# A three-stage pair layer on 8 cores: the inverse roots of the projection's variances are computed by GpSimd instead of VectorE

**Profile.** The page is one execution under the profiler, slowest core; times in us unless marked ns, Lnnn a source line. Parts: engine busy times, 40 slices in busy tenths (PEclk is TensorE's granted clock), DMA queues, the critical chain, the costliest instruction groups (busy, mean ns, idle before and its releaser), DMA issues. The chain is left out here.

```text
span 1375.1 us, 20624 instructions; the slowest of 8 cores (1370.0 to 1375.1 us)
## 1 busy us (share of the span) xinstructions
PE 1099.5 (80%) x5489; PEld 821.8 (60%) x5489; DVE 1253.1 (91%) x2645; ACT 951.2 (69%) x1779; POOL 961.5 (70%) x901
## 2 busy tenths in 40 slices
PE   4999998999988899999967667675765764999893
PEld 2888886777767677777754334343343433767672
DVE  6777789999999999999949999999999996799998
ACT  1777788889888898888966546554554552466665
POOL 3767567778777777777768766677577564567774
PEclk8999999999999999999988877787787776999997
DMA  8577788988888998989769666776676645635532
GB/s 244 142 199 191 188 210 245 251 256 247 237 257 231 270 247 237 264 247 252 228 195 295 179 210 181 214 192 210 177 203 210 176 117 160 222 131 190 184 138 93
DMA packets 116896, 286.03 MB, mean 208 GB/s; under 512 B 8240, under 2 KB 82480, under 8 KB 107696
## 3 DMA queue, kind: packets, MB, share of 16 engines
q1 hardware_dynamic: 116784, 284.73, 71.5%
HBM read 180.88 MB, written 103.81 MB: 207 GB/s over the span
## 5 line engine op out<-in xcount | busy, mean ns | idle before, releaser
L661 POOL TENSOR_TENSOR gated_b<-linear,gate 128x512 f32<-128x512 f32 x192 | 247.6, 1290 | 126.3 <-ACT linear L602 115.2
L909 POOL TENSOR_TENSOR b_low<-incoming,b_high 128x384 fp32r<-128x384 f32 x128 | 162.8, 1280 | 131.4 <-ACT b_high L886 131.2
L943 PE MATMUL ps_x<-b_high,at_low 128*48 128x384 f32 x384 | 116.1, 422 | 157.8 <-DVE at_low L860 157.5
L643 POOL TENSOR_TENSOR zn<-incoming,rstd 128x384 f32<-128x384 f32 x252 | 205.0, 828 | 40.7 <-DVE rstd L476 40.7
L856 DVE TENSOR_TENSOR b_low<-incoming,b_high 128x384 fp32r<-128x384 f32 x256 | 230.5, 937 | 2.0 <-ACT b_high L886 2.0
L484 DVE TENSOR_TENSOR zt_low<-ps_zt,zt_high 128x512 fp32r<-128x512 f32 x288 | 196.8, 684 | 36.6 <-ACT zt_high L590 36.5
L450 DVE BATCH_NORM_STATS2 stats<-incoming 128x6 f32<-128x256 f32 x576 | 224.5, 424 | 3.6 <-DMA incoming<-z_all 3.6
L596 ACT ACTIVATE gate<-ps_gate,bgb_col 128x512 f32<-128x512 f32 x267 | 185.6, 695 | 39.2 <-PE ps_gate L715 32.3
L886 ACT ACTIVATE b_high<-incoming 128x1152 fp32r<-128x1152 f32 x128 | 144.8, 1158 | 66.5 <-PE ps_x L943 56.7
L590 ACT ACTIVATE zt_high<-ps_zt 128x512 fp32r<-128x512 f32 x288 | 173.4, 602 | 16.5 <-PE ps_zt L707 14.9
L707 PE MATMUL ps_zt<-identity,zn 128*128 128x128 f32 x1152 | 173.7, 274 | 9.4 <-POOL zn L655 9.4
(11 more groups left out here) (161 smaller groups left out, 2643.2 us busy)
## 6 DMA issues: line engine op xcount, KB each, us to landing
incoming<-z_all SPq DMA_DIRECT2D x144, 512.0 KB, 9.4
b_scratch<-gated_b SPq DMA_DIRECT2D x71, 1024.0 KB, 6.8
incoming<-b_scratch SPq DMA_DIRECT2D x122, 576.0 KB, 6.2
gate_scratch<-own_gates SPq DMA_DIRECT2D x36, 256.0 KB, 3.4
x_scratch<-x_out SPq DMA_DIRECT2D x64, 144.0 KB, 2.8
fxt<-x_scratch SPq DMA_DIRECT2D x12, 768.0 KB, 8.1
fgate<-gate_scratch SPq DMA_DIRECT2D x12, 768.0 KB, 9.5
fz<-z_rows SPq DMA_DIRECT2D x12, 768.0 KB, 10.5
```

The costliest lines, as they stand in the source:

```text
L643: pool.tensor_tensor(zn[g % zn_ring][:, NORM_ACT:GT], z_tiles(g)[:, NORM_ACT:GT], scale, ALU.mult)\
L661: pool.tensor_tensor(to, linear[of_pool(g) % linear_slots][:], gate[g % gate_slots][:], ALU.mult)\
L909: last = pool.tensor_tensor(b_low[d % split_ring][:, n], b_raw[d % B_RING][:, n], b_high[d % split_ring][:, n].bitcast(F32), ALU.subtract)
L943: last = pe.matmul(ps_x[(d // PAIR) % x_ring][0:R, d % PAIR, 0:L], left[d % split_ring][:, j], right[d % split_ring][:, j], start=k == 0, ...
```

**Starting point.**

- time, median of 3 runs: 1377.11 us (1375.53 to 1377.49)
- profiled execution, slowest core: 1375.1 us span (cores: 1370.0 to 1375.1 us)
- busy, whole span: PE 1099.5 us (80%), DVE 1253.1 (91%), ACT 951.2 (69%), POOL 961.5 (70%)
- HBM read, written: 180.88 MB, 103.81 MB: 207 GB/s over the span
- granted TensorE clock, mean of the slowest core: 0.910; 1.00 in each stretch from 60 to 700 us

**Reference program.**

```
z_n = layernorm(z, norm_g, norm_b)              # (x - mu) * rsqrt(var + 1e-5) * g + b
a = linear(z_n, Wa, ba) * sigmoid(linear(z_n, Wga, bga))
b = linear(z_n, Wb, bb) * sigmoid(linear(z_n, Wgb, bgb))
x = einsum('bijd,bjkd->bikd', a, b)
x = layernorm(x, normo_g, normo_b)
z = z + linear(x, Wo, bo) * sigmoid(linear(z_n, Wgo, bgo))
...                                             # second layer, token by token, layernorm at its end
```

**Change tried.** GpSimd computes the inverse roots. [...] They stand in front of GpSimd's work of five of each nine groups, ending in the group whose normalisation uses them first. VectorE no longer has root instructions between its others; it now waits, before it overwrites a batch's statistics, also for the roots made of them. The first batch's roots, which stood among VectorE's preparation of the weights, stand ahead of GpSimd's first normalisation.

```diff
+ROOT_GROUPS = 5
-FACTOR_STEPS = 2 + 3 * NEWTON_STEPS
+FACTOR_STEPS = 2 + 4 * NEWTON_STEPS
...
-                if t == 0 and g % STATS_G == 0 and s - STATS_RING < own_batches:
-                    wait_normed(dve, STATS_G * (s - STATS_RING + 1))
+                if t == 0 and g % STATS_G == 0:
+                    wait(dve, factor_steps, (s - STATS_RING + 1) * FACTOR_STEPS)
+                    if s - STATS_RING < own_batches:
+                        wait_normed(dve, STATS_G * (s - STATS_RING + 1))
...
-            def factor_step(s, n):
-                wait(dve, factor_steps, s * FACTOR_STEPS + n)
-                root = factors(s)
-                if n == 0:
-                    dve.wait_ge(measured, (s + 1) * STATS_G * (GT // 2))
-                    squares = stats[s % STATS_RING][:, :, 2:6:3]
-                    done = dve.tensor_scalar(variance[:].rearrange("p (m t) -> p m t", t=2), squares,
-                                             1.0 / D, EPS, ALU.mult, ALU.add)
-                elif n == 1:
-                    wait_normed(dve, STATS_G * (s - STATS_RING + 1))
-                    done = dve.tensor_scalar(root.bitcast(I32), variance[:].bitcast(I32), -0.5, RSQRT_BITS,
-                                             ALU.mult, ALU.add)
-                elif n % 3 == 2:
-                    done = dve.tensor_tensor(term[:], root, root, ALU.mult)
-                elif n % 3 == 0:
-                    done = dve.scalar_tensor_tensor(term[:], term[:], -0.5, variance[:], ALU.mult, ALU.mult)
-                else:
-                    done = dve.scalar_tensor_tensor(root, term[:], 1.5, root, ALU.add, ALU.mult)
-                done.then_inc(factor_steps, 1)
...
-            def prepare_split_and_factors():
+            def prepare_split():
...
             for g in range(groups):
...
-                factor_step_between(g, 0)
                 if g + STATS_AHEAD < groups:
                     measure_pair(g + STATS_AHEAD, 0)
-                factor_step_between(g, 1)
                 if g + STATS_AHEAD < groups:
                     measure_pair(g + STATS_AHEAD, 2)
-                factor_step_between(g, 2)
                 if g > GROUPS_OWN and not by_pool(g - 1):
                     apply_gate(g - 1)
-                factor_step_between(g, 3)
...
+            def factor_step(s, n):
+                wait(pool, factor_steps, s * FACTOR_STEPS + n)
+                root = factors(s)
+                if n == 0:
+                    pool.wait_ge(measured, (s + 1) * STATS_G * (GT // 2))
+                    squares = stats[s % STATS_RING][:, :, 2:6:3]
+                    done = pool.tensor_scalar(variance[:].rearrange("p (m t) -> p m t", t=2), squares,
+                                              1.0 / D, EPS, ALU.mult, ALU.add)
+                elif n == 1:
+                    wait(pool, normed_act, STATS_G * (s - STATS_RING + 1) - GROUPS_OWN)
+                    done = pool.tensor_scalar(root.bitcast(I32), variance[:].bitcast(I32), -0.5, RSQRT_BITS,
+                                              ALU.mult, ALU.add)
+                elif n % 4 == 2:
+                    done = pool.tensor_tensor(term[:], root, root, ALU.mult)
+                elif n % 4 == 3:
+                    done = pool.tensor_tensor(term[:], term[:], variance[:], ALU.mult)
+                elif n % 4 == 0:
+                    done = pool.tensor_scalar(term[:], term[:], -0.5, 1.5, ALU.mult, ALU.add)
+                else:
+                    done = pool.tensor_tensor(root, term[:], root, ALU.mult)
+                done.then_inc(factor_steps, 1)
+
+            def factor_steps_after(g):
+                s, k = divmod(g + STATS_AHEAD - STATS_G, STATS_G)
+                if 0 < s < stats_batches and k < ROOT_GROUPS:
+                    for n in range(FACTOR_STEPS * k // ROOT_GROUPS, FACTOR_STEPS * (k + 1) // ROOT_GROUPS):
+                        factor_step(s, n)
...
+            for n in range(FACTOR_STEPS):
+                factor_step(0, n)
             for g in range(NORM_AHEAD):
                 normalise_own(g)
             pool.wait_ge(weights_made, all_made)
             for g in range(groups):
+                factor_steps_after(g)
                 if g + NORM_AHEAD < GROUPS_OWN:
                     normalise_own(g + NORM_AHEAD)
```

More of the change, by code:

```diff
@@ L499, in gate_own @@
                                       ALU.mult).then_inc(own_gated, 1)
-            def prepare_split_and_factors():
+            def prepare_split():
                 dve.wait_ge(weights_multiplied, products)
                 for k, n in enumerate(bias_columns):
-                    factor_step(0, k)
                     dve.tensor_tensor(const[n][:], psum_col[:, k:k + 1], col[n][:], ALU.add).then_inc(weights_made, 1)
-                factor_step(0, 2)
                 dve.tensor_tensor(const["ble"][:], col["bl"][:], col["be"][:], ALU.add).then_inc(weights_made, 1)
-                factor_step(0, 3)
                 dve.tensor_scalar(const["br"][:], col["br"][:], float(L), None, ALU.mult).then_inc(weights_made, 1)
-                factor_step(0, 4)
                 dve.tensor_tensor(const["Wo"][:], scaled_wo, psum_wo, ALU.subtract).then_inc(weights_made, 1)
-                factor_step(0, 5)
                 dve.tensor_tensor(const["Wle"][:], raw["Wl"][:], raw["We"][:], ALU.add).then_inc(weights_made, 1)
-                for n in range(6, FACTOR_STEPS):
-                    factor_step(0, n)
                 dve.tensor_tensor(centred_own, scaled_own, psum_own, ALU.subtract).then_inc(weights_made, 1)
@@ L532, in prepare_low @@
                         .then_inc(weights_made, 1)
[L534 to L539, removed]
             prepare_scaled()
@@ L543, in _ @@
                 measure(g)
-            prepare_split_and_factors()
+            prepare_split()
             measure(STATS_G)
@@ L550, in _ @@
                 measure(g)
[L551 to L554, removed]
+            for g in range(2 * STATS_G, STATS_AHEAD):
                 measure(g)
```

**Predicted.** VectorE set nine groups at 18.96 us; with the roots moved, GpSimd would set them at 14.7 + 3.7 = 18.4 us. Saving 0.55 us times 28 batches, about 15 us, gave 1363 us, range 1338 to 1386.

**Effect.** Run time went up by 2.0%.

The changed kernel takes 1402.33 us (median of 4 runs, 1402.04 to 1402.48), beside 1376.32 us for the kernel before in the same comparison: a ratio of 1.0198, 95% interval 1.0178 to 1.0219. It is about 26 us slower; 15 us of gain were forecast. The profiled execution after is 1400.3 us long on its slowest core.

A forecast was written before the change was run, and what follows sets the result against it.

The forecast's parts named there:

- VectorE set the pace before, and its root instructions were the reason: 252 groups of b: VectorE, busy 18.23 of 18.96 us per nine groups, sets them; freed, they could fall to 16.5 us.
- Most of the root instructions' time on VectorE was not work: Projection's groups of b: five small root instructions on VectorE; one's 96 runs last 170 to 1248 ns for the same 36 columns.
- 14 steps cost GpSimd 3.7 us: GpSimd, per nine groups of b: nine products at 0.28 us and five one-input steps at 0.23 make 3.7 us.
- GpSimd becomes the engine that sets the pace and its waits close up: 252 groups of b: GpSimd needs 14.7 + 3.7 = 18.4 us per nine groups; its waits for ScalarE's copies should close up.
- The forecast's way to a slower kernel: Groups of b: dependent GpSimd step costs 0.35 us, nine groups take 0.6 us longer, kernel 1394 us; slower had chance 0.25.
- Nothing in the own groups and in the later stages: Core's own 36 groups, where TensorE is busy 97% of the time, and the two stages behind: no gain expected.

**Why the prediction was wrong.**

**The main cause.** The change made the roots a link in a circle of waits. GpSimd can start the 14 root steps of a batch only when VectorE has measured the batch's last tokens, one group of the loop before; it ends them 11.0 us later, between its other work; ScalarE can't go on until then, because its next instruction scales the first group with those roots; VectorE waits for what ScalarE makes behind that; and VectorE's measurement of the next batch's last tokens stands four groups further on, 8.9 us later. Those two and 0.2 us of handover make 20.1 us for nine groups, though GpSimd has only 18.8 us of work in them. Giving the measurement one more group of lead (18, not 17), with all else the same, brought nine groups to 18.76 us and the kernel from 1402.3 to 1370.6 us. Scaling with the roots of the batch before, which cuts the circle at ScalarE's wait, brought 1366.3 us in one run.

**VectorE set the pace before, and its root instructions were the reason: right.** With only the Newton steps left out of VectorE's roots the kernel took 1309.8 us, and nine groups 16.57 us; the prediction read 16.5 from four groups of transposes that nothing disturbed. That run also shortened the chain of roots that ScalarE and GpSimd wait for. What speaks for VectorE's work rather than the chain is that VectorE stood idle for only 12 us between 200 and 600 us of the kernel before.

**Most of the root instructions' time on VectorE was not work: right, and the trace tells what it was.** In the timeline they end just after a GpSimd instruction ends. In the kernel before a root instruction of VectorE started at 510.92 us, lasted 0.97 and ended at 511.89, with GpSimd's product of 510.54 ending at 511.82; the one of 512.16 ended at 512.67, with GpSimd's scaling ending at about 512.61. The Trainium skill, page "SBUF — State Buffer", section "Who interferes with whom", says that a VectorE instruction with two SBUF inputs contends with a GpSimd instruction that reads SBUF, and calls the ports that they share an exclusive lock; this trace agrees for the instructions with two tensor inputs (the Newton step that lasted 0.97 us lasts 0.17 at its shortest). The first guess, which has one tensor input, was lengthened as well: the one of 509.21 ended at 509.84, beside a product of GpSimd that ended at 509.80, and its median is 636 ns where the shortest is 182. On GpSimd the same arithmetic was not lengthened: its 96 products of root and term lasted 255 to 306 ns. From the kernel before:

```profile
L469 DVE TENSOR_SCALAR rstd<-variance x27: 182/636/669, 185.2 to 679.2; 128x36 int32<-128x36 int32 x27
...
510.54 1.28 POOL L661 TENSOR_TENSOR gated_b<-linear,gate 128x512 f32<-128x512 f32 x1
...
510.92 0.97 DVE L474 SCALAR_TENSOR_TENSOR newton_term<-newton_term,variance 128x36 f32<-128x36 f32 x1
```

**14 steps cost GpSimd 3.7 us: too small, but not the failure.** The prediction took 0.28 us for a product and 0.23 for a one-input step, each with 0.08 to the next step. Measured without that, a product takes 0.25 to 0.26 us and a one-input step 0.22 to 0.24, and where two steps follow each other the second starts 0.30 to 0.36 us after the first. Where each batch was scaled with the roots of the batch before, nine groups took 18.77 us; less the 14.6 us of the other work (nine scalings at a pitch of 0.79, six products of linear part and gate at 1.25) that is 4.2 us, or 0.30 a step. So GpSimd's work is 18.8 us and not 18.4. By this term alone the gain would have been 0.2 us x 28 = 6 us instead of 15, and the kernel with one more group of lead gained about that (1370.6 beside 1376.7 us; by its interval 1 to 9 us).

**GpSimd becomes the engine that sets the pace and its waits close up: wrong. This is the step that failed.** The prediction added up GpSimd's work and took the sum for the period. GpSimd's waits for ScalarE's copies did close up (47.1 us between 200 and 600 us before, none after), but a new one came, 1.27 us ahead of each batch's first root step, 24 us in 400; and ScalarE, which had waited 7.9 us for roots in that stretch, waited 77.0 us. Its wait before and after:

```profile
ACT zn L582 <- DVE rstd L476: 7.9, 21, 0.6
...
ACT zn L503 <- POOL rstd L604: 77.0, 20, 3.9
```

The prediction never asked when the first step may start and when the last one must be done: the steps begin just behind the measurement and end right in front of the scaling that uses the roots, so every us that GpSimd needs between the first and the last of them (11.0) lengthens the round. With six steps for the 14 (two of the three Newton steps left out) GpSimd would have about 16.4 us of work by these prices, less than the 16.57 us that nine groups took without the Newton steps on VectorE, and nine groups still took 17.58 us: the circle's 20.1 less eight steps at 0.30 to 0.32.

**The forecast's way to a slower kernel: wrong in its cause.** It was a GpSimd step of 0.35 us, which gives 1394 us. The step came out at 0.30 us, and the loss was larger for another reason.

**Nothing in the own groups and in the later stages: right for the stages, not for the own groups.** The later stages kept their 665 us. The own groups ended 5.6 us earlier by the slowest cores; on the eight cores their last product started at 181.0 to 182.9 us before and at 171.9 to 177.1 after. ScalarE waited 16.7 us and not 20.9 for the preparation of the weights, from which VectorE's root instructions are gone. But with one more group of lead, where they are gone as well, the own groups ended at 179.1 to 182.0 us, so that can't be the whole cause, and it stays open.

**What to carry to other kernels.**

When a chain of work moves to another engine, don't only add it to that engine's sum. Write down what its first step waits for and who waits for its last, and follow the loop round through all engines: the time from release to use, plus the time until the next release, is a period of its own, and it can be longer than any engine's work. Its sign in this profile is that the engines on the circle, the busiest too, each wait once a round (3.9 us ScalarE, 4.9 VectorE, 1.3 GpSimd). The cheapest remedy here was one more group of lead: one constant was worth 32 us. Three more groups of lead brought only 13 us; VectorE then waited for loads, and doing the chain in two bursts cost 25 us more than the changed kernel.

**What the runs showed of the hardware that wasn't expected.**

A stop of TensorE can cost more than its length. It didn't happen each time: of nine such stops between 200 and 400 us, each of 2.17 to 2.19 us, seven were followed by a lower clock and two (before 301.3 and 362.6 us) were not. From 200 to 600 us the clock was 0.94 on average. In the changed kernel itself, whose stops of TensorE before a transpose last 0.9 us at most between 200 and 600 us, the clock stayed at 1.00 from 150 to 720 us: the loss in its projection has nothing to do with the clock.

The small GpSimd instructions of this kernel cost much the same whatever they did: 36 columns took 0.22 to 0.24 us with one input and 0.25 to 0.26 with two (where 512 columns with two inputs took 1.29), and each step of a dependent chain came 0.30 to 0.36 us after the one before. In this kernel each step waits for the semaphore of the one before. The Trainium skill, page "GPSIMD Engine Reference", section "2.1 Instruction dispatch", says that consecutive instructions are not a barrier between GpSimd's cores, so that a wait on the completion semaphore is wanted where one reads partitions that another core wrote. The steps here read the partitions that they write, and no run shows whether this chain needs its waits: a chain without them was not tried.
